# The projection's bias moves to TensorE, ScalarE evicts straight into the residual, and VectorE follows a step later

## The chip, the cores and the metric

The kernel runs on one core of a Trainium2 chip. The metric is the device time of the whole program in microseconds. Work is done by five engines that each run their own queue in order: TensorE (matmuls, called PE in the profile, with its weight loads as PEld), VectorE (DVE), ScalarE (ACT), GpSimd (POOL) and SyncE (SP), which issues DMAs. They meet only through semaphores that one engine raises and another waits for.

## The reference

A transformer block on 4 images of 56x56 tokens with 64 channels:

```python
h = tok(x)                    # shifted-window attention, 4x4 windows, 8 heads, ends in out @ w2.T + b2
h = concat([cls_tok, h], axis=1)              # 3137 rows per image
h = h + attn(layernorm(h))    # linear attention: y = phi (theta^T g) / N, then W, plus its input
h = h + ffn(layernorm(h))     # 8 experts, top 2 by gate score, hidden width 256
```

Linear attention has no softmax, so everything that it needs of the tokens is one 64x64 Gram matrix (with a column of sums) of the normalised rows per image.

## The kernel before, in words

The program has three stages. In the first, 28 groups of windows go through attention; its output, transposed, stays in SBUF as two f16 halves, `o_h` and `o_l`. The third computes the experts for 25 blocks. The change lies in the second, between them.

The second stage works through 25 blocks: 24 of 512 tokens (four rows of 128 tokens by 64 channels, so 128x256 values) and a last one, number 24 (G1), of the 64 tokens left over of each image and the class token. One block goes through these steps, each on a fixed engine:

- `project` on TensorE: twelve matmuls (four times hi x hi, hi x lo, lo x hi) into PSUM bank 0 or 1.
- `ln1` on VectorE (L735): PSUM plus the bias `b2_bc` into `h2`, a buffer of two.
- `keep` on ScalarE (L569): a copy of `h2` into `res`, the residual, which holds all blocks.
- `stats1`, `moments1`, `epsilon1` on VectorE (L301, L307 and L309, L315): four BN_STATS, a small memset and four BN_AGGR, then variance + eps as a tensor_scalar on 128x4 values.
- `ln_rstd` on GpSimd (L319): the power -1/2 of those 128x4 values.
- `normal1` on VectorE (L325): four tensor_scalar instructions, (x - mean) * rstd, each of 128x64 f32 values.
- `ln_high` on ScalarE (L331): the f16 high half of the normalised block. `ln_low` on GpSimd (L335): the low half.
- `turn_gram` on TensorE (L953, L956): four transposes into PSUM and four matmuls into the Gram matrix. `turned1` on ScalarE (L583) evicts the transposes.

On each engine `blocks_of` writes the order: in step s it calls every function of its list, in the list's order, for block s minus the number beside it. Before, VectorE's list is moments 1, normalise 2, epsilon 1, bias addition 0, statistics 0. ScalarE's is turned 3, high 2, keep 0, and GpSimd's is power 1, low 2. Steps 0 to 3 and the last five are written out, those between run in a loop of two steps, in which buffers are addressed by the loop's counter. TensorE's order is written by hand: `project` of block r + 3 and then `turn_gram` of block r. After the stage, VectorE, TensorE and GpSimd build the mixing matrices from the Gram matrices, and GpSimd adds a constant row to `res` (L469).

The semaphores that matter: `h_done` (projection done), `h_ready` (block evicted), `kept` (residual copied), `lveps`, `lrstd`, `lnorm`, `lhi`, `llo` (the layer norm's steps in order).

Of the kernel before, what the change touches and what calls it, by code (L numbers as in the profile page):

```python
# [7 lines left out]
P = 128  # L8
F32 = mybir.dt.float32
F16 = mybir.dt.float16  # L10
# [17 lines left out]
NT = T // P  # L28
# [15 lines left out]
def swin_linattn_moe(nc, x, first, tables, late, ident, cls, f1, fb1, f2, fb2, out):  # L44
    ctx = ExitStack()
    with ctx:
        def sb(name, shape, dt=F32):
            return ctx.enter_context(nc.sbuf_tensor(name, shape, dt))
# [29 lines left out]
        f2_h = sb("f2_h", [P, E * NM, C], F16)  # L78
        f2_l = sb("f2_l", [P, E * NM, C], F16)
        fb2_sb = sb("fb2_sb", [P, E * C], F16)  # L80
        one_rows = sb("one_rows", [P, P], F16)
# [64 lines left out]
        def bank(i, n=1):  # L146
            return ps[:, 512 * i:512 * (i + n)]
# [37 lines left out]
        def o_dst(buf, g, ip):  # L185
# [10 lines left out]
                 "mA mB ends_done ends_copied gram_right mp_sum mp_hi y_done y_ready cadd xa_ready xb_ready gate_done gate_ready "  # L196
                 "gdiff gmax gahead gshift gcount gsel gtotal grec comb_ready cls_in kept vb_done vb_ready gexp "
                 "z_done h_hi h_lo e_done ye_ready yc_ready acc_ready stored0 stored1 fw_load fw_hi fw_lo").split()
# [210 lines left out]
        def _(pool):  # L409
# [39 lines left out]
            def expert_low(g, u):  # L449
                if g < NPIECE - 5:  # L450
# [5 lines left out]

            blocks_of(pool, [(lambda r, u, w, nt: ln_rstd(pool, r + 1, u, w, nt), 1),
                             (lambda r, u, w, nt: ln_low(pool, r + 1, u, w, nt), 2)])


            pool.wait_ge(S["kept"], G1 + 1)
            pool.wait_ge(S["mB"], MB)
# [41 lines left out]
        def _(act):  # L504
# [61 lines left out]
            def keep(r, u, w, nt):  # L566
                act.wait_ge(S["h_ready"], r + 1)
                if w == P:
                    ins = nc.scalar.activation(res[:, bass.ds(r * NT, NT), :], h2[u][:, :, :], ACT.Copy)  # L569
                else:  # L570
                    ins = nc.scalar.activation(res_t[0:TAIL, :, :], h2[u][0:TAIL, :, :], ACT.Copy)
                ins.then_inc(S["kept"], 1)

# [5 lines left out]
            def turned1(r, u, w, nt):  # L579
# [7 lines left out]
                ins.then_inc(S["t_copied"], 1)  # L587
            blocks_of(act, [(turned1, 3), (high1, 2), (keep, 0)])

# [36 lines left out]
        def _(dve):  # L626
# [16 lines left out]
            dve.wait_ge(S["vb_done"], 1)  # L643
            nc.vector.tensor_tensor(b2_bc[:, :], bank(7)[:, 0:C], b2_bc[:, :], ALU.add).then_inc(S["vb_ready"], 1)

            def scores(g, u):
# [73 lines left out]

            dve.wait_ge(S["vb_ready"], 1)
            dve.wait_ge(S["late"], 3 * 16)

            def ln1(r, u, w, nt):
                dve.wait_ge(S["h_done"], r + 1)
                if past(r, 2):
                    dve.wait_ge(S["kept"], r - 1)
                    dve.wait_ge(S["lnorm"], r - 1)
                n = min(w, P if w == P else TAIL)
                src = ps_h[u][0:n, 0:nt * C].rearrange("p (t c) -> p t c", c=C)  # L730
                rows = h2[u][0:w, 0:nt, :]
                if w != P:
                    nc.vector.tensor_copy(rows[n:w], res_t[n:w, :, :]).then_inc(S["cls_in"], 1)
                    dve.wait_ge(S["cls_in"], 1)
                nc.vector.tensor_tensor(rows[0:n], src, b2_bc[0:n, None, :].broadcast_to([n, nt, C]),  # L735
                                        ALU.add).then_inc(S["h_ready"], 1)
# [126 lines left out]
        def _(pe):  # L863
# [65 lines left out]
            pe.wait_ge(S["o_hi"], 2 * AB)  # L929
            pe.wait_ge(S["late"], 3 * 16)  # L930
            for b in range(B):
                nc.tensor.matmul(ps_g[b], x1t_t[:, B * TW:B * TW + P], wpk_h[:, 0:P + 1], start=True, stop=False,
                                 skip_group_check=True)

            def project(r, u, w, nt):
                if past(r, 2):
                    pe.wait_ge(S["h_ready"], r - 1)
                n = P if w == P else TAIL
                for t in range(nt):
                    first = r * T + r // NB * TAIL + t * P if w == P else t * TOK + NB * T  # L940
                    cols = bass.ds(first, n)
                    dst = ps_h[u][0:n, t * C:(t + 1) * C]
                    nc.tensor.matmul(dst, o_h[:, cols], w2_h, start=True, stop=False)
                    nc.tensor.matmul(dst, o_h[:, cols], w2_l, start=False, stop=False)
                    ins = nc.tensor.matmul(dst, o_l[:, cols], w2_h, start=False, stop=True)
                ins.then_inc(S["h_done"], 1)
# [17 lines left out]
            nc.tensor.matmul(right_row, gb_sb, ww_sb, start=True, stop=True).then_inc(S["ends_done"], 1)  # L964
            for r in range(3):
                project(r, r % 2, P, NT)
            pe.wait_ge(S["ends_copied"], 3)
            for b in range(B):
                if b == 0:
                    for u in range(2):  # L970
                        project(u + 3, 1 - u, P, NT)
                        turn_gram(u, u, P, NT, b)
                with pe.Fori(int(b == 0), NB // 2 - 2 * (b == B - 1)) as i:
                    for u in range(2):
                        r = i * 2 + (b * NB + u)
                        project(r + 3, 1 - u, P, NT)
                        turn_gram(r, u, P, NT, b)
            for r in range(G1 - 4, G1):
                if r + 3 <= G1:
                    project(r + 3, (r + 3) % 2, *((P, NT) if r + 3 < G1 else (TW, B)))  # L980
                turn_gram(r, r % 2, P, NT, B - 1)
# [177 lines left out]
```

## Time and profile before

| | |
|---|---|
| Median of 3 runs | 719.44 us (716.12 to 720.83) |
| The profiled execution's own time | 721.62 us |
| Its span | 719.8 us |
| Busy: TensorE, VectorE, ScalarE, GpSimd | 630.3, 599.5, 504.3, 513.5 us |
| Second stage in the span | about 251 to 318 us |

The span runs from the first to the last instruction; 1.8 us of the time lie around it. Busy shares are means over stages with different limits, so the stage that the change touches has to be read by itself. In the rows below, times are microseconds from the span's start unless marked ns.

### The profile page before, as it was taken

To read this page: it belongs to the slowest core of one execution; us is meant where nothing else is said; L and a number is where in the kernel's file an instruction comes from. 1 tells how busy PE (TensorE), PEld (TensorE's weight loads), DVE (VectorE), ACT (ScalarE), POOL (GpSimd) and SP (SyncE) were. 2 spreads that over 40 slices of the span, in tenths; PEclk is the share of its full clock that TensorE was granted. 3 is DMA by queue.
4 is the path that set the end of the run, shared out by engine and by line. 5 is a ranking of instruction groups with operands and counts; after the bars stand their busy time and mean duration, and the time that the engine had idled before them with its cause. 6 is when DMAs were issued, how large, how long until landed. Compare 5 with 4: busy or idle time off the path is not lost.

```text
span 719.8 us, 40430 instructions
## 1 busy us (share of the span) xinstructions
PE 630.3 (88%) x16428; PEld 483.3 (67%) x16428; DVE 599.5 (83%) x1787; ACT 504.3 (70%) x1132; POOL 513.5 (71%) x694
## 2 busy tenths in 40 slices
PE   3698999999999757756999999999999999999995
PEld 2587887888788756644666666666666666666665
DVE  3564677877978399955999999999999999999993
ACT  3665588878976244432788887888878888878884
POOL 5454467757664166632888888888888888888887
PEclk9999967757666555555999999999999999999998
DMA  6122212111200000000000000000000000000000
GB/s 177 30 68 68 68 38 69 40 45 39 63 20 15 4 1 1 0 1 1 10 10 10 8 7 13 9 7 7 7 7 15 7 7 7 7 15 7 9 10 13
DMA packets 22366, 16.97 MB, mean 24 GB/s; under 512 B 14377, under 2 KB 20010, under 8 KB 22314
## 3 DMA queue, kind: packets, MB, share of 16 engines
q1 hardware_dynamic: 22314, 16.27, 8.6%
q8 instruction: 33, 0.54, 0.3%
q14 instruction: 19, 0.16, 0.1%
HBM read 9.84 MB, written 3.21 MB: 18 GB/s over the span
## 4 chain that ended last, share of the span: by engine, by line
PE 34%; POOL 25%; issue 16%; DVE 14%; ACT 7%; POOLq 1%; DMA 1%; SPq 0%; ACTq 0%; DVEq 0%
POOL yc L487 12%; POOL acc L493 10%; PE ps L909 9%; PE ps L922 9%; DVE ln_n L325 4%; PE ps L893 4%; DVE hl L855 2%; POOL xt L335 2%; DVE smax L301 2%; PE ps L874 2%; ACT hh L613 2%; DVE h L735 1%; ACT ye L621 1%; ACT xa L602 1%; PE ps L876 1%
## 5 line engine op out<-in xcount | busy, mean ns | idle before, releaser
L855 DVE SCALAR_TENSOR_TENSOR hl<-ps,hh 128x512 f16<-128x512 f32 (+1 forms) x400 | 258.8, 666 | 6.1 <-ACT hh L613 2.7
L613 ACT ACTIVATE hh<-ps 128x512 f16<-128x512 f32 (+1 forms) x400 | 232.9, 587 | 37.7 <-PE ps L1046 37.2
L1061 PEld LDWEIGHTS ps<-f_h,hh 128*128 128x128 f16 x1600 | 147.4, 98 | 75.7 <-DVE hl L855 38.3
L1061 PE MATMUL ps<-f_h,hh 128*128 128x64 f16 x1600 | 181.9, 193 | 17.5 <-DVE hl L855 17.5
L1063 PE MATMUL ps<-f_h,hl 128*128 128x64 f16 x1600 | 182.0, 193 | 0.0
L1062 PE MATMUL ps<-f_l,hh 128*128 128x64 f16 x1600 | 182.0, 193 | 0.0
L1062 PEld LDWEIGHTS ps<-f_l,hh 128*128 128x128 f16 x1600 | 143.9, 98 | 19.9
L1045 PE MATMUL ps<-xa,w_h 128*128 128x512 f16 (+1 forms) x400 | 151.2, 378 | 0.0
L487 POOL TENSOR_TENSOR yc<-ye,comb 128x256 f32<-128x256 f32 (+1 forms) x200 | 130.5, 652 | 29.0 <-ACT ye L621 11.2
L1046 PE MATMUL ps<-xb,w_l 128*128 128x512 f16 (+1 forms) x400 | 150.9, 377 | 0.0
L1063 PEld LDWEIGHTS ps<-f_h,hl 128*128 128x128 f16 x1600 | 144.2, 98 | 0.0
L493 POOL TENSOR_TENSOR acc<-acc,yc 128x256 f32<-128x256 f32 (+1 forms) x175 | 128.7, 736 | 13.7
L319 POOL TENSOR_TENSOR ln_r<-ln_v,half_neg 128x4 f32<-128x4 f32 (+1 forms) x50 | 50.8, 1016 | 40.3 <-DVE ln_v L315 40.3
L621 ACT ACTIVATE ye<-ps 128x256 f32<-128x256 f32 (+1 forms) x200 | 75.7, 378 | 2.9 <-POOL yc L487 2.1
L529 ACT ACTIVATE spread_buf<-q_s,first_consts 128x448 f16<-128x448 f16 x112 | 65.7, 657 | 15.9 <-DVE q_s L681 15.9
L922 PE MATMUL ps<-px,spread_buf 64*64 64x32 f16 x3136 | 71.8, 195 | 2.7 <-issue 2.7
L909 PEld LDWEIGHTS ps<-k_h,spread_buf 64*64 64x64 f16 x1568 | 67.6, 131 | 9.3 <-issue 9.2
L922 PEld LDWEIGHTS ps<-px,spread_buf 64*64 64x64 f16 x3136 | 68.6, 130 | 3.4 <-issue 2.9
L909 PE MATMUL ps<-k_h,spread_buf 64*64 64x16 f16 x1568 | 70.1, 186 | 0.0
L909 PE MATMUL ps<-k_l,spread_buf 64*64 64x16 f16 x1568 | 69.3, 185 | 0.0
L909 PEld LDWEIGHTS ps<-k_l,spread_buf 64*64 64x64 f16 x1568 | 67.9, 131 | 0.0
L652 DVE SCALAR_TENSOR_TENSOR sc<-ps,score_tables 128x448 f32<-128x448 f32 x28 | 17.5, 625 | 59.5 <-PE ps L909 59.5
(148 smaller groups left out, 1402.2 us busy)
## 6 DMA issues: line engine op xcount, KB each, us to landing
xf<-in_x SPq DMA_DIRECT2D x24, 224.0 KB, 3.7
xv<-xs SPq DMA_DIRECT2D x28, 112.0 KB, 2.0
out_dram<-acc SPq DMA_DIRECT2D x24, 128.0 KB, 2.0
stage<-in_f SPq DMA_DIRECT2D x12, 128.0 KB, 3.2
xf<-in_x SPq DMA_DIRECT2D x8, 112.0 KB, 2.7
stage<-in_fb SPq DMA_DIRECT2D x4, 128.0 KB, 3.3
late_consts<-in_late SPq DMA_DIRECT2D x1, 357.0 KB
score_tables<-in_tables SPq DMA_DIRECT2D x1, 344.0 KB, 5.4
```

The costliest lines, as they stand in the source:

```text
L487: nc.gpsimd.tensor_tensor(yc[0:w, 0:nt, :], ye[e % 2][0:w, 0:nt, :], comb[u][0:w, 0:nt, e:e + 1].broadcast_to([w, nt, C]), ALU.mult).then_ ...
L493: nc.gpsimd.tensor_tensor(acc[u][0:w, 0:nt, :], first, yc[0:w, 0:nt, :], ALU.add).then_inc(S["acc_ready"], 1)
L613: nc.scalar.activation(hh[e % 2][:, m, 0:n], z_src(e, m, n), ACT.Relu).then_inc(S["h_hi"], 1)
L621: nc.scalar.activation(ye[f % 2][0:w, 0:nt, :], y_src(f, w, nt), ACT.Copy).then_inc(S["ye_ready"], 1)
L855: nc.vector.scalar_tensor_tensor(hl[e % 2][:, m, 0:n], z_src(e, m, n), 0.0, hh[e % 2][:, m, 0:n], ALU.max, ALU.subtract).then_inc(S["h_lo" ...
L909: ins = nc.tensor.matmul(ps_s[u % 2][rows, cols], q, k[rows, cols], start=k is k_h, stop=k is k_l)
L922: ins = nc.tensor.matmul(ps_o[u % 2][rows, n * 2 * WIN:(n + 1) * 2 * WIN], v_block(u % 2, rows, n, a), probs, start=k == 0, stop=k == 3)
L1045: nc.tensor.matmul(z_src(e, m, n), w1_h[:, cols], xa[u][:, 0:n], start=True, stop=False)
L1046: nc.tensor.matmul(z_src(e, m, n), w1_l[:, cols], xb[u][:, 0:n], start=False, stop=True).then_inc(S["z_done"], 1)
L1061: nc.tensor.matmul(dst, hi, f2_h[:, f * NM + m, :], start=False, stop=False, skip_group_check=True)
L1062: nc.tensor.matmul(dst, hi, f2_l[:, f * NM + m, :], start=False, stop=False, skip_group_check=True)
L1063: ins = nc.tensor.matmul(dst, lo, f2_h[:, f * NM + m, :], start=False, stop=m == NM - 1, skip_group_check=True)
```

## The change

The bias is split into two f16 halves (`b2_h`, row 0 high, row 32 low) at the program's start. In every block a matmul of `one_rows` (ones in rows 0 and 32) with it opens the PSUM group of 256 columns, and the projection's twelve matmuls accumulate on it. ScalarE's `keep` then evicts PSUM straight to `res` and raises `h_ready`. `ln1`, its buffer in this stage and the semaphores `kept` and `cls_in` are gone. VectorE reads statistics and normalises from `res`. The lists become: VectorE moments 2, statistics 1, epsilon 2, normalise 3; ScalarE keep 0, high 3, turned 4; GpSimd power 2, low 3. TensorE projects block r + 4 ahead of `turn_gram` of block r, where it was r + 3.

```diff
-            blocks_of(pool, [(lambda r, u, w, nt: ln_rstd(pool, r + 1, u, w, nt), 1),
-                             (lambda r, u, w, nt: ln_low(pool, r + 1, u, w, nt), 2)])
-            pool.wait_ge(S["kept"], G1 + 1)
+            blocks_of(pool, [(lambda r, u, w, nt: ln_rstd(pool, r + 1, u, w, nt), 2),
+                             (lambda r, u, w, nt: ln_low(pool, r + 1, u, w, nt), 3)])
             pool.wait_ge(S["mB"], MB)
...
             def keep(r, u, w, nt):
-                act.wait_ge(S["h_ready"], r + 1)
+                act.wait_ge(S["h_done"], r + 1)
                 if w == P:
-                    ins = nc.scalar.activation(res[:, bass.ds(r * NT, NT), :], h2[u][:, :, :], ACT.Copy)
+                    dst, n = res[:, bass.ds(r * NT, NT), :], P
                 else:
-                    ins = nc.scalar.activation(res_t[0:TAIL, :, :], h2[u][0:TAIL, :, :], ACT.Copy)
-                ins.then_inc(S["kept"], 1)
+                    dst, n = res_t[0:TAIL, :, :], TAIL
+                src = ps_h[u][0:n, 0:nt * C].rearrange("p (t c) -> p t c", c=C)
+                nc.scalar.activation(dst, src, ACT.Copy).then_inc(S["h_ready"], 1)
...
-            blocks_of(act, [(turned1, 3), (high1, 2), (keep, 0)])
+            blocks_of(act, [(keep, 0), (high1, 3), (turned1, 4)])
...
+            dve.wait_ge(S["vb_ready"], 1)
+            nc.vector.tensor_copy(b2_h[:, :], b2_bc[:, :]).then_inc(S["vb_ready"], 1)
+            dve.wait_ge(S["vb_ready"], 2)
+            nc.vector.tensor_tensor(b2_h[32:33, :], b2_bc[32:33, :], b2_h[32:33, :], ALU.subtract).then_inc(S["vb_ready"], 1)
...
-            def ln1(r, u, w, nt):
...
+            def kept_rows(r, w):
+                return res[:, bass.ds(r * NT, NT), :] if w == P else res_t[0:w, :, :]
 
             def stats1(r, u, w, nt):
                 dve.wait_ge(S["h_ready"], r + 1)
-                ln_stats(dve, h2[u][0:w, 0:nt, :], u, w, nt)
+                ln_stats(dve, kept_rows(r, w), u, w, nt)
 
             def moments1(r, u, w, nt):
+                if past(r, 2):
+                    dve.wait_ge(S["lnorm"], r - 1)
                 ln_moments(dve, r + 1, u, w, nt)
...
-                ln_normalise(dve, h2[u][0:w, 0:nt, :], r + 1, u, w, nt)
-            blocks_of(dve, [(moments1, 1), (normal1, 2), (epsilon1, 1), (ln1, 0), (stats1, 0)])
+                ln_normalise(dve, kept_rows(r, w), r + 1, u, w, nt)
+            blocks_of(dve, [(moments1, 2), (stats1, 1), (epsilon1, 2), (normal1, 3)])
...
+                nc.tensor.matmul(ps_h[u][0:n, 0:nt * C], one_rows[:, 0:n], b2_h[:, None, :].broadcast_to([P, nt, C]), start=True,
+                                 stop=False, skip_group_check=True)
...
-                        project(r + 3, 1 - u, P, NT)
+                        project(r + 4, u, P, NT)
                         turn_gram(r, u, P, NT, b)
```

VectorE in the second stage, one step in the loop, before. `smax` is the buffer of the statistics, `ln_m` that of the moments, `ln_v` of the variance, `ln_n` of the normalised rows:

```order
L307 MEMSET pad 128x1 [waits lstats]
L309 BN_AGGR ln_m<-smax 128x2 x4
L750 REGISTER_ALU
L325 TENSOR_SCALAR ln_n<-h,ln_m,ln_r 128x64 [waits lrstd,llo]
L325 TENSOR_SCALAR ln_n<-h,ln_m,ln_r 128x64 x3
L315 TENSOR_SCALAR ln_v<-ln_m 128x4 [waits lmean]
L725 REGISTER_ALU
L735 TENSOR_TENSOR h<-ps,first_consts 128x256 [waits lnorm,kept,h_done]
L301 BN_STATS smax<-h 128x6 [waits h_ready]
L301 BN_STATS smax<-h 128x6 x3
```

VectorE now, one step, from the steps written out behind the loop (lines are those of the changed file):

```order
L308 MEMSET pad 128x1 [waits lstats,lnorm]
L310 BN_AGGR ln_m<-smax 128x2 x4
L302 BN_STATS smax<-res 128x6 [waits h_ready]
L302 BN_STATS smax<-res 128x6 x3
L316 TENSOR_SCALAR ln_v<-ln_m 128x4 [waits lmean]
L326 TENSOR_SCALAR ln_n<-res,ln_m,ln_r 128x64 [waits lrstd,llo]
L326 TENSOR_SCALAR ln_n<-res,ln_m,ln_r 128x64 x3
```

The addition is gone, and behind the variance step, which releases GpSimd's power, now stand the four normalise instructions of the block before. In the loop an ISA row (a register step that works out an address) stands ahead of each statistics and normalise instruction:

```order
L316 TENSOR_SCALAR ln_v<-ln_m 128x4 [waits lmean]
L326 ISA [waits lrstd,llo]
L326 TENSOR_SCALAR ln_n<-res,ln_m,ln_r 128x64
L326 ISA
L326 TENSOR_SCALAR ln_n<-res,ln_m,ln_r 128x64
L326 ISA
L326 TENSOR_SCALAR ln_n<-res,ln_m,ln_r 128x64
```

Before, only the eviction's copy and the transposed blocks had such a row in this stage, on ScalarE. ScalarE, one step in the loop, before:

```order
L583 ISA [waits t_done]
L583 ACTIVATE spread_buf<-ps 128x512
L331 ACTIVATE xt<-ln_n 128x4x64 [waits lnorm,g_done]
L567 REGISTER_ALU
L569 ISA [waits h_ready]
L569 ACTIVATE res<-h 128x256
```

And now:

```order
L573 ISA [waits h_done]
L573 ACTIVATE res<-ps 128x256
L331 REGISTER_ALU [waits g_done]
L332 ACTIVATE xt<-ln_n 128x4x64 [waits lnorm]
L584 ISA [waits t_done]
L584 ACTIVATE spread_buf<-ps 128x512
```

The high half no longer stands behind the eviction of a transposed block. On GpSimd the rows are the same as before, power and low half in turn, each one step later.

## Rows read from the trace of the kernel before

**Rows 1.** Second stage: length, busy us of PE, PEld, DVE, ACT, POOL, granted clock:

```profile
262.00:310.00 48.00, 33.77 (x380) 29.61 (x380) 45.45 (x291) 22.92 (x57) 31.38 (x39) 0.50 0.00 1
```

**Rows 2.** Timeline of VectorE over one block: start us, us, what:

```profile
265.57 0.16 DVE L315 TENSOR_SCALAR ln_v<-ln_m 128x4 f32<-128x4 f32 x1
265.78 0.42 DVE L735 TENSOR_TENSOR h<-ps,first_consts 128x256 f32<-128x256 f32 x1
266.24 0.61 DVE L301 BATCH_NORM_STATS2 smax<-h 128x6 f32<-128x64 f32 x4
266.89 0.18 DVE L309 BATCH_NORM_AGGREGATE ln_m<-smax 128x2 f32<-128x6 f32 x1
...
267.18 0.97 DVE L325 TENSOR_SCALAR ln_n<-h,ln_m,ln_r 128x64 f32<-128x64 f32 x4
268.07 0.15 DVE L315 TENSOR_SCALAR ln_v<-ln_m 128x4 f32<-128x4 f32 x1
```

**Rows 3.** Timelines of GpSimd and ScalarE over the same block:

```profile
265.81 1.01 POOL L319 TENSOR_TENSOR ln_r<-ln_v,half_neg 128x4 f32<-128x4 f32 x1 [0.88 <-DVE ln_v L315]
266.78 0.66 POOL L335 TENSOR_TENSOR xt<-ln_n,xt 128x256 f16<-128x256 f32 x1
...
266.23 0.41 ACT L331 ACTIVATE xt<-ln_n 128x256 f16<-128x256 f32 x1
266.53 0.41 ACT L569 ACTIVATE res<-h 128x256 f32 x1
```

**Rows 4.** L325, then L315, in 262:308 and in 345:675: ns min/median/max:

```profile
L325 DVE TENSOR_SCALAR ln_n<-h,ln_m,ln_r x76: 297/302/312, 262.2 to 307.9; 128x64 f32<-128x64 f32 x76
L325 DVE TENSOR_SCALAR ln_n<-h,ln_m,ln_r x84: 298/302/632, 357.4 to 660.9; 128x64 f32<-128x64 f32 x84
L315 DVE TENSOR_SCALAR ln_v<-ln_m x18: 153/156/158, 263.1 to 305.6; 128x4 f32<-128x4 f32 x18
L315 DVE TENSOR_SCALAR ln_v<-ln_m x22: 153/323/335, 348.4 to 665.8; 128x4 f32<-128x4 f32 x22
```

**Rows 5.** Timelines of VectorE and GpSimd at two places of the expert stage:

```profile
599.39 1.30 DVE L325 TENSOR_SCALAR ln_n<-h,ln_m,ln_r 128x64 f32<-128x64 f32 x4
599.79 0.62 POOL L487 TENSOR_TENSOR yc<-ye,comb 128x256 f32<-128x256 f32 x1 [0.17 <-POOL acc L493]
...
529.62 0.32 DVE L315 TENSOR_SCALAR ln_v<-ln_m 128x4 f32<-128x4 f32 x1
529.19 0.73 POOL L493 TENSOR_TENSOR acc<-acc,yc 128x256 f32<-128x256 f32 x1
```

**Rows 6.** Timelines of VectorE and GpSimd at the last block's copy:

```profile
310.83 0.28 DVE L733 COPY h<-res_t 1x256 f32<-1x256 f32 x1
310.86 1.13 POOL L319 TENSOR_TENSOR ln_r<-ln_v,half_neg 128x4 f32<-128x4 f32 x1 [0.87 <-DVE ln_v L315]
```

**Rows 7.** L785 between 370 and 380, its register step on VectorE's queue:

```profile
L785 DVEq FUSED_REGOPS  x1: 86/86/86, 375.3 to 375.3; - x1
```

**Rows 8.** Timeline of TensorE, two blocks:

```profile
262.56 0.61 PE L953 MATMUL ps<-id_h,xt 128*128 128x128 f16 x4 [0.89 <-POOL xt L335]
262.95 0.64 PE L956 MATMUL ps<-xt 128*128 128x129 f16 x4
...
263.99 0.24 PE L945 MATMUL ps<-weights_h,o_l 128*128 128x64 f16 x1
264.99 0.61 PE L953 MATMUL ps<-id_h,xt 128*128 128x128 f16 x4 [0.75 <-POOL xt L335]
...
266.69 0.22 PE L945 MATMUL ps<-weights_h,o_l 128*128 128x64 f16 x1
```

**Rows 9.** Timelines: first and last full normalise group, last Gram matmuls:

```profile
254.68 0.95 DVE L325 TENSOR_SCALAR ln_n<-h,ln_m,ln_r 128x64 f32<-128x64 f32 x4
309.73 0.97 DVE L325 TENSOR_SCALAR ln_n<-h,ln_m,ln_r 128x64 f32<-128x64 f32 x4
317.85 0.62 PE L956 MATMUL ps<-xt 65*128 65x129 f16 x4
```

More of the change, by code:

```diff
@@ L79, in swin_linattn_moe @@
         f2_l = sb("f2_l", [P, E * NM, C], F16)
+        b2_h = sb("b2_h", [P, C], F16)
         fb2_sb = sb("fb2_sb", [P, E * C], F16)
@@ L196, in swin_linattn_moe @@
                  "mA mB ends_done ends_copied gram_right mp_sum mp_hi y_done y_ready cadd xa_ready xb_ready gate_done gate_ready "
-                 "gdiff gmax gahead gshift gcount gsel gtotal grec comb_ready cls_in kept vb_done vb_ready gexp "
+                 "gdiff gmax gahead gshift gcount gsel gtotal grec comb_ready vb_done vb_ready gexp "
                  "z_done h_hi h_lo e_done ye_ready yc_ready acc_ready stored0 stored1 fw_load fw_hi fw_lo").split()
@@ L719, in _ @@
                         (turn, 4), (pairs, 5), (expert_low, 11)], None)
-            dve.wait_ge(S["vb_ready"], 1)
             dve.wait_ge(S["late"], 3 * 16)
-            def ln1(r, u, w, nt):
[L725 to L736, printed above, removed]
+            def kept_rows(r, w):
+                return res[:, bass.ds(r * NT, NT), :] if w == P else res_t[0:w, :, :]
             def stats1(r, u, w, nt):
                 dve.wait_ge(S["h_ready"], r + 1)
-                ln_stats(dve, h2[u][0:w, 0:nt, :], u, w, nt)
+                ln_stats(dve, kept_rows(r, w), u, w, nt)
             def moments1(r, u, w, nt):
+                if past(r, 2):
+                    dve.wait_ge(S["lnorm"], r - 1)
                 ln_moments(dve, r + 1, u, w, nt)
@@ L930, in _ @@
             pe.wait_ge(S["late"], 3 * 16)
+            pe.wait_ge(S["vb_ready"], 3)
             for b in range(B):
@@ L942, in project @@
                     dst = ps_h[u][0:n, t * C:(t + 1) * C]
-                    nc.tensor.matmul(dst, o_h[:, cols], w2_h, start=True, stop=False)
-                    nc.tensor.matmul(dst, o_h[:, cols], w2_l, start=False, stop=False)
-                    ins = nc.tensor.matmul(dst, o_l[:, cols], w2_h, start=False, stop=True)
+                    nc.tensor.matmul(dst, o_h[:, cols], w2_h, start=False, stop=False, skip_group_check=True)
+                    nc.tensor.matmul(dst, o_h[:, cols], w2_l, start=False, stop=False, skip_group_check=True)
+                    ins = nc.tensor.matmul(dst, o_l[:, cols], w2_h, start=False, stop=True, skip_group_check=True)
                 ins.then_inc(S["h_done"], 1)
@@ L964, in _ @@
             nc.tensor.matmul(right_row, gb_sb, ww_sb, start=True, stop=True).then_inc(S["ends_done"], 1)
-            for r in range(3):
+            for r in range(4):
                 project(r, r % 2, P, NT)
@@ L970, in _ @@
                     for u in range(2):
-                        project(u + 3, 1 - u, P, NT)
+                        project(u + 4, u, P, NT)
                         turn_gram(u, u, P, NT, b)
@@ L975, in _ @@
                         r = i * 2 + (b * NB + u)
-                        project(r + 3, 1 - u, P, NT)
+                        project(r + 4, u, P, NT)
                         turn_gram(r, u, P, NT, b)
             for r in range(G1 - 4, G1):
-                if r + 3 <= G1:
-                    project(r + 3, (r + 3) % 2, *((P, NT) if r + 3 < G1 else (TW, B)))
+                if r + 4 <= G1:
+                    project(r + 4, r % 2, *((P, NT) if r + 4 < G1 else (TW, B)))
                 turn_gram(r, r % 2, P, NT, B - 1)
```

## The prediction

> **What bounds the kernel now.** I read the page's 40 slices first: VectorE and TensorE are nearly full at both ends of the span and sag in between, and the diff touches only that middle, the 25 blocks of projection, layer norm and Gram matrix from 251 to 318 us. So the table by stretch comes next: there VectorE is busy 45.45 of 48 us, TensorE 33.77 at a granted clock of 0.50 (its lower level, 1.2 GHz), GpSimd 31.38, ScalarE 22.92 [rows 1]. The timeline of one block then shows what sets the pace: VectorE starts the bias addition L735 at 265.78 and ends the same cycle with the next variance step at 268.07, 2.50 us after the one at 265.57 [rows 2]. Its row is back to back: addition 0.46, statistics 0.65, aggregate 0.29, normalise 0.89, variance plus epsilon 0.21, counted start to start; 2.50.
>
> A second chain closes in the same 2.50 us, and it decides the forecast. GpSimd starts its power (L319) 0.08 after VectorE's variance step ends (265.73 to 265.81), takes 1.01, and follows at once with the low half (L335), 0.66, to 267.44 [rows 2, 3]. The first normalise starts at 267.18, while L335 still runs, and ends at about 267.48, just behind it.
>
> The table of durations tells why that matters. In this stage all 76 normalise instructions last 297 to 312 ns and the variance step 153 to 158. In the expert stage the same two shapes reach 632 and 335 ns, the variance step with a median of 323 [rows 4]. The timeline there shows the reason: four normalise instructions take 1.30 us instead of 0.97, and GpSimd's L487 lies in the middle of them, 599.79 to 600.41 [rows 5]. The group ends at 600.69; less 0.22 for its last instruction, the one that GpSimd got ahead of ended 0.05 behind L487. A variance step under L493 lasts 0.32 and ends 0.02 behind it, at 529.94 [rows 5]. So a VectorE tensor_scalar on f32 in SBUF and a GpSimd instruction exclude each other, and whoever comes second waits to the other's end. It works both ways: the copy L733 is of the same kind, and the power that started 0.03 after it took 1.13 instead of 1.01 [rows 6]. BN_STATS, BN_AGGR and the addition from PSUM lie under the power in every block and lose nothing [rows 2, 3]. The order of the kernel before puts GpSimd's power beside just those three.
>
> The Trainium skill (SBUF: State Buffer, section Who interferes with whom) has this as an exclusive lock on the port pair that VectorE and GpSimd share, held for the whole instruction. By that rule the power would hold a normalise instruction too, which gives the loop of 2.84 us below; the holds in [rows 4, 5] agree with it, and no row shows a tensor_scalar that starts under a power.
>
> **The change, part by part.** *Bias addition off VectorE.* It takes 0.46 of the 2.50 us [rows 2]. In its place ScalarE evicts PSUM to `res` once, where it copied h2 to `res` before (0.41, [rows 3]); 128x256 either way, so ScalarE's work stays at some 1.43 of a block. The statistics are one step behind the eviction, which covers it.
>
> *Register work.* `res` is addressed by the loop's counter, so each of the eight statistics and normalise instructions in the loop now has an ISA step ahead of it. The one such step on VectorE in the trace takes 86 ns, from 375.3, and its instruction starts at 375.4 [rows 7]. Statistics follow each other by 0.13 ((0.61-0.21)/3), normalise by 0.22 ((0.97-0.30)/3) [rows 2]. Fully hidden it costs nothing; fully shown (0.165 apart for statistics, 0.15 before the first normalise, 0.09 for counters) 0.38. VectorE alone would need aggregate 0.29, statistics 0.52, variance 0.15, normalise with a drained pipe behind it (the aggregate now waits for `lnorm` of the instruction just before it) 1.01: 1.97 us, with register work 1.97 to 2.35. I take 2.10, since most of it runs under the engine's own instructions.
>
> *Bias on TensorE.* One more matmul of 256 columns a block. Four transposes of 128 columns take 0.39 start to start (262.56 to 262.95), so 256 columns about 0.21 at this clock. A block of TensorE is 1.48 (262.56 to 264.04) and becomes 1.69, or 1.96 where register steps spread the projection (264.99 to 266.74 is 1.75) [rows 8]. It fits under 2.10; were TensorE to set the pace, 1.96 would still be less than now.
>
> *Order.* VectorE now runs, per step: aggregate, statistics, variance, normalise. GpSimd runs power, low half as before. The power is released by the variance step, and what follows that step on VectorE is no longer the addition but the four normalise instructions. That is the collision. One loop, from the end of a variance step:
> - power starts at 0.08, waits some 0.07 for the first normalise that already runs (0.12 was paid behind the copy [rows 6]), and ends at 0.08 + 0.07 + 1.01 = 1.16;
> - the second normalise ends 0.05 later, as in [rows 5], the third and fourth 0.22 each: 1.66;
> - ScalarE's high half: 0.03 to start, 0.41: 2.10 [rows 3];
> - GpSimd's low half: 0.07 to start, 0.65: 2.82. Meanwhile VectorE did aggregate and statistics (done at about 2.5) and stands at the next variance step, a tensor_scalar as well, which ends 0.02 after GpSimd, as in [rows 5]: 2.84.
>
> So 2.84 us per block against 2.50, +0.34. Both ends: if the power does not hold VectorE at all, normalise ends at 1.0, high half 1.44, low half 1.51 to 2.16, variance 2.2; if it also gets ahead of the first normalise, 2.84 + 0.22 = 3.06. I take 2.84, because every GpSimd instruction that the trace shows over a tensor_scalar held it to its end. The register steps then cost nothing, as VectorE waits anyway.
>
> *Start and end.* Between the end of the first normalise group (254.68 + 0.95 = 255.63) and that of block 22 (309.73 + 0.97 = 310.70) lie 22 blocks of 2.503 [rows 9]. Start: the first eviction comes 0.2 later behind the bias matmul, the pipeline is one step longer, and the power of block 1 lies over the first normalise: group 0 ends at 256.9, +1.3 (without the hold 256.2, +0.6). End: from 310.70 to the last Gram matmul (317.85 + 0.62 = 318.47) there are 7.8 us, in which the last high half stands behind the eviction of a transposed block. In the new order it does not; power, low half, normalise, high, low, transposes and Gram are about 6.2 by the same durations, -1.6 (without the hold 5.3, -2.5).
>
> *The rest.* The split of b2 is two small VectorE instructions among the start-up work, before the first scores can come; a copy of 256 columns takes 0.28 [rows 6], so 0 to 0.6, and I take 0. `kept` and `cls_in` vanish; GpSimd waited for `mB` behind `kept` anyway: nothing. From 318.5 on all engines run the same rows; nothing is added there, and the lead of four blocks only makes TensorE's results wait.
>
> **Sum.** 22 x 0.337 = +7.4, start +1.3, end -1.6: +7.1. The profiled execution took 721.62 (span 719.8 and 1.8 around it), 2.2 above the median of the runs, 719.44. So 728.7 for an execution like it, and **726.5** against the median, +1.0%.
>
> **Rivals.**
> *The power holds nobody.* For it: it reads and writes only 128x4 values in its 1.01 us, so its accesses may be brief, and the only tensor_scalar-like case shows it as the one who waits [rows 6]. Against: L335 and L487 hold to the end. Then the loop is power 1.09, or normalise and high half 1.44, low half, variance: 2.2. 22 x -0.30 = -6.7, start +0.6, end -2.5: -8.6, **711**. Chance 0.23.
> *VectorE alone sets the pace.* That needs the low half, too, to miss the variance step; against it stands the 323 ns median of [rows 4]. 2.10 us: 22 x -0.40 = -8.9, +0.6, -2.8: -11, **708**. Chance 0.07.
> *GpSimd gets ahead of all four.* Were the register steps (0.15 before the first normalise) to make it late, the power would be granted first and four normalise instructions would follow it: 3.06, 22 x 0.56 = +12.2 and -0.3 at the ends: **731**. It decides where the first normalise starts more than 0.2 after the variance step. Chance 0.08.
> *Nothing moves.* One of the holds is shorter than counted and the loop comes to 2.5 again: 22 x 0, ends -0.3 to -1: **719**. Chance 0.09.
> Forecast as above, loop 2.7 to 2.95, time 723 to 729.5: chance 0.53.
>
> **How the numbers follow.** About 1% (7.2 us) is what a measurement of this kernel can tell from no change; the runs before spread over 716.12 to 720.83. The forecast straddles that line: 0.26 of its 0.53 lies within, 0.27 above. Faster: 0.15 of the first rival's 0.23 (711 is 1.2% down) and the second's 0.07: 0.22. Same: 0.26 + 0.08 + 0.09 = 0.43. Slower: 0.27 + 0.08 = 0.35. The range takes in the forecast, the first rival and the unmoved case, and leaves out the second rival, most of the third and a little of the tails: 710 to 730. The likeliest case alone is 723 to 729.5.
>
> **What would show it.** Right: in the new profile the second of four normalise instructions lasts over 0.8 us instead of 0.30, the variance step about 0.3 to 0.45, and the distance between powers is 2.8. The first rival: normalise stays at 0.30 and the distance is 2.2. The register steps show as statistics more than 0.13 apart. I am wrong at the root if the normalise instructions lie free of the power, for instance because `lrstd` or `llo` holds them elsewhere, or if TensorE's block, with the bias, passes 2.5.

## The result, and the profile after

The changed kernel took 709.78 us (median of 4 runs, 708.21 to 713.32) where the kernel before, on the same chip, took 720.13 (716.12 to 721.94): a ratio of 0.986, interval 0.982 to 0.990. That is 10.4 us faster, against a forecast of 726.5 in a range of 710 to 730. It lies just outside the range and on the other side of no change. The profiled execution took 708.51 us, with a span of 706.6. Every ratio leaves out executions over 1.5% above the fastest of the same kernel (one in the first kernel of experiment 3, two in the last of experiment 7), while the medians take in all.

The second stage runs here from 246.0 (its first matmul) to 305.5 (the end of the last Gram matmul), 59.57 us, where it was 248.5 to 318.5, 69.95 us. The stage after it, from the last Gram matmul to the span's end, takes 401.06 where it took 401.37. The stage ahead of it ends 2.6 us earlier, though nothing in it changed but the split of the bias: over the profiled executions of this study the second stage starts between 244.4 and 256.1, and it is there that a kernel's runs scatter. So the second stage alone gives -10.38, which is what the medians give.

The table by stretch, then a stretch of its loop on VectorE, GpSimd and ScalarE, all of the changed kernel. First the stretch (columns as in [rows 1]):

```profile
262.00:300.00 38.00, 28.32 (x361) 22.91 (x359) 36.42 (x257) 22.23 (x54) 30.06 (x37) 0.86 0.00 1
300.00:310.00 10.00, 6.06 (x48) 4.74 (x48) 4.59 (x16) 2.89 (x7) 2.92 (x4) 0.50 0.01 2
```

VectorE's timeline, the counterpart of [rows 2]:

```profile
264.81 0.38 DVE L316 TENSOR_SCALAR ln_v<-ln_m 128x4 f32<-128x4 f32 x1
265.10 0.97 DVE L326 TENSOR_SCALAR ln_n<-res,ln_m,ln_r 128x64 f32 x4
...
266.23 0.38 DVE L310 BATCH_NORM_AGGREGATE ln_m<-smax 128x2 f32<-128x6 f32 x4
266.52 0.57 DVE L302 BATCH_NORM_STATS2 smax<-res 128x6 f32 x4
267.01 0.27 DVE L316 TENSOR_SCALAR ln_v<-ln_m 128x4 f32<-128x4 f32 x1
```

GpSimd's and ScalarE's, the counterpart of [rows 3]:

```profile
265.27 1.01 POOL L320 TENSOR_TENSOR ln_r<-ln_v,half_neg 128x4 f32<-128x4 f32 x1
266.60 0.65 POOL L336 TENSOR_TENSOR xt<-ln_n,xt 128x256 f16<-128x256 f32 x1 [0.33 <-ACT xt L332]
...
266.11 0.42 ACT L332 ACTIVATE xt<-ln_n 128x256 f16<-128x256 f32 x1 [0.92 <-DVE ln_n L326]
266.43 0.58 ACT L584 ACTIVATE spread_buf<-ps 128x512 f16 x1
267.25 0.38 ACT L573 ACTIVATE res<-ps 128x256 f32 x1 [0.24 <-PE ps L943]
```

The four normalise instructions start at 265.10 and end at 266.07. GpSimd's power runs from 265.27 to 266.28: it starts while the first of them runs and lies over the other three from start to end. The four take 0.97 together, as before. The loop is then normalise to 266.07, ScalarE's high half 266.11 to 266.53, the low half 266.60 to 267.25, and the variance step, which starts at 267.01 and ends only at 267.28, 0.03 behind the low half. The variance step before it ended at 265.19: 2.09.

The durations, in 262:300 (ns min/median/max), the counterpart of [rows 4] and of [rows 7]:

```profile
L326 DVE TENSOR_SCALAR ln_n<-res,ln_m,ln_r x72: 300/306/315, 263.0 to 299.4; 128x64 f32 x64, 128x64 f32<-128x64 f32 x8
L326 DVEq FUSED_REGOPS  x64: 57/57/75, 262.9 to 294.6; - x64
L316 DVE TENSOR_SCALAR ln_v<-ln_m x18: 266/382/443, 262.8 to 298.4; 128x4 f32<-128x4 f32 x18
```

None of 72 normalise instructions was held. Each of the 18 variance steps was, by GpSimd's low half: 266 to 443 ns, where they took 153 to 158 [rows 4]. Where the steps are written out, behind the loop, the pieces slip against each other and the low half meets the normalise group (timelines of VectorE and GpSimd):

```profile
299.41 0.30 DVE L326 TENSOR_SCALAR ln_n<-res,ln_m,ln_r 128x64 f32<-128x64 f32 x1
...
300.24 1.43 DVE L326 TENSOR_SCALAR ln_n<-res,ln_m,ln_r 128x64 f32<-128x64 f32 x4
...
300.30 0.65 POOL L336 TENSOR_TENSOR xt<-ln_n,xt 128x256 f16<-128x256 f32 x1 [0.36 <-ACT xt L332]
300.90 1.00 POOL L320 TENSOR_TENSOR ln_r<-ln_v,half_neg 65x4 f32<-65x4 f32 x1
```

The group takes 1.43 instead of 0.97. The low half, 300.30 to 300.95, lies over its start, and the power, 300.90 to 301.90, over the rest of it. The 0.46 more is the low half's: an instruction held from 300.24 to about 301.0 lasts 0.76, 0.46 over 0.30, and for the power nothing is left.

TensorE's block, the counterpart of [rows 8], and the two ends of the stage, that of [rows 9] (first normalise group, last Gram matmuls):

```profile
265.22 0.49 PE L951 MATMUL ps<-id_h,xt 128*128 128x128 f16 x4 [0.83 <-POOL xt L336]
265.50 0.64 PE L954 MATMUL ps<-xt 128*128 128x129 f16 x4
265.93 0.42 PE L935 MATMUL ps<-b_h,one_rows 128*128 128x256 f16 x1
...
266.90 0.21 PE L943 MATMUL ps<-weights_h,o_l 128*128 128x64 f16 x1
267.38 0.60 PE L951 MATMUL ps<-id_h,xt 128*128 128x128 f16 x4 [0.27 <-POOL xt L336]
...
252.45 1.00 DVE L326 TENSOR_SCALAR ln_n<-res,ln_m,ln_r 128x64 f32<-128x64 f32 x4 [0.24 <-POOL ln_r L320]
304.91 0.62 PE L954 MATMUL ps<-xt 65*128 65x129 f16 x4
```

Group 0 of the normalised blocks ends at 253.45 and group 22 at 299.71 (the 0.30 at 299.41 is its last instruction): 46.26 us for 22 blocks, **2.103 each**, where it was 2.503. Counted from the stage's first matmul, group 0 ends at +7.49, where it was +7.10. From group 22 to the last Gram matmul are 5.82 us, where they were 7.77. The difference: 22 x -0.400 = -8.80, +0.39, -1.95, in sum -10.36.

### The profile page after: what moved, and what is told of

It is laid out like the page before. It is cut to its first block, busy times and chain, and to the rows that moved or that the text cites. A ratio compares the mean times of both kernels' runs of the same rounds, so it can differ in the third digit from the quotient of the medians.

```text
span 706.6 us, 40604 instructions
## 1 busy us (share of the span) xinstructions
PE 625.1 (88%) x16453; PEld 477.2 (68%) x16453; DVE 591.3 (84%) x1763; ACT 504.7 (71%) x1132; POOL 513.4 (73%) x694
## 4 chain that ended last, share of the span: by engine, by line
PE 36%; POOL 21%; issue 17%; DVE 15%; ACT 7%; POOLq 1%; DMA 1%; DVEq 1%; SPq 0%; ACTq 0%
POOL yc L487 10%; PE ps L917 9%; PE ps L904 9%; POOL acc L493 8%; DVE ln_n L326 4%; DVE hl L850 4%; PE ps L888 4%; ACT hh L614 2%; PE ps L869 2%; POOL xt L336 2%; ACT ye L622 2%; ACT xa L603 1%; DVE smax L302 1%; PE ps L1044 1%; PE ps L870 1%
## 5 line engine op out<-in xcount | busy, mean ns | idle before, releaser
L487 POOL TENSOR_TENSOR yc<-ye,comb 128x256 f32<-128x256 f32 (+1 forms) x200 | 130.1, 650 | 29.3 <-ACT ye L622 11.4
L493 POOL TENSOR_TENSOR acc<-acc,yc 128x256 f32<-128x256 f32 (+1 forms) x175 | 128.6, 735 | 13.7
L904 PEld LDWEIGHTS ps<-k_h,spread_buf 64*64 64x64 f16 x1568 | 65.1, 128 | 8.8 <-issue 8.7
L332 ACT ACTIVATE xt<-ln_n 128x256 f16<-128x256 f32 (+1 forms) x50 | 20.8, 417 | 69.2 <-DVE ln_n L326 69.2
L904 PE MATMUL ps<-k_h,spread_buf 64*64 64x16 f16 x1568 | 67.7, 184 | 0.0
L904 PE MATMUL ps<-k_l,spread_buf 64*64 64x16 f16 x1568 | 66.9, 183 | 0.0
```

What stands on the lines that cost most here:

```text
L487: nc.gpsimd.tensor_tensor(yc[0:w, 0:nt, :], ye[e % 2][0:w, 0:nt, :], comb[u][0:w, 0:nt, e:e + 1].broadcast_to([w, nt, C]), ALU.mult).then_ ...
L493: nc.gpsimd.tensor_tensor(acc[u][0:w, 0:nt, :], first, yc[0:w, 0:nt, :], ALU.add).then_inc(S["acc_ready"], 1)
L904: ins = nc.tensor.matmul(ps_s[u % 2][rows, cols], q, k[rows, cols], start=k is k_h, stop=k is k_l)
```

## The experiments

What is called loop below is worked out in the same way for each kernel: from the end of normalise group 0 to that of group 22, over 22. Ratios are to the kernel before, run on the same chip. The line numbers of each kernel are its own.

### 1. Is it the kind of instruction or its place?

The power's place on GpSimd is taken by a product of 128x256 f32 values, which streams through SBUF as the low half does. The reciprocal deviation is left out (it is the constant 1.0), and nobody's data depend on the product.

```diff
+        def stream(pool, m, u, w, nt):
+            pool.wait_ge(S["lveps"], m)
+            pool.wait_ge(S["lrstd"], m - 1)
+            nc.gpsimd.tensor_tensor(h2[1][:, :, :], h2[0][:, :, :], h2[0][:, :, :], ALU.mult).then_inc(S["lrstd"], 1)
...
-            blocks_of(pool, [(lambda r, u, w, nt: ln_rstd(pool, r + 1, u, w, nt), 2),
+            blocks_of(pool, [(lambda r, u, w, nt: stream(pool, r + 1, u, w, nt), 2),
                              (lambda r, u, w, nt: ln_low(pool, r + 1, u, w, nt), 3)])
```

> The changed kernel, but in the second stage GpSimd's power is replaced by a product over 128x256 f32 values in SBUF (0.73 us where it ran before, against 1.01), and the normalise step multiplies by 1.0 instead of the reciprocal deviation, which is left out there. Theory of the kind: an instruction that reads and writes all the time holds normalise to its end, the power with its 128x4 values does not; then normalise ends 0.5 later, the loop is about 2.6 us and the time 12 us longer, 722, although GpSimd has less to do. Theory of the place: nothing that starts once normalise runs can hold it; then 2.10 and 710 as without the edit.

Measured: 717.84 us, ratio 0.997 (0.994 to 0.999), loop 2.434. VectorE, GpSimd, and the durations in 262:300:

```profile
279.32 0.27 DVE L316 TENSOR_SCALAR ln_v<-ln_m 128x4 f32<-128x4 f32 x1
279.50 1.35 DVE L331 TENSOR_SCALAR ln_n<-res,ln_m,ln_r 128x64 f32 x4
...
279.74 0.61 POOL L326 TENSOR_TENSOR h<-h 128x256 f32<-128x256 f32 x1 [0.18 <-DVE ln_v L316]
...
L331 DVE TENSOR_SCALAR ln_n<-res,ln_m,ln_r x63: 300/302/677, 262.5 to 299.8; 128x64 f32 x63
```

The product starts within 0.08 of where the power started (here 0.15 behind the variance step's end, the power 0.08) and is over in 0.61 instead of 1.01, and yet the normalise group takes 1.35 instead of 0.97. So it is the kind: the expectation had that right and the size too large (2.6 and 722). The forecast's own sum, with a holder of 0.61 in place of 1.01, gives 2.84 - 0.40 = 2.44; 2.434 was measured. Its arithmetic came out right for an instruction that holds. The power isn't one.

### 2. A longer power

If the power held VectorE for a part of its length that 128x4 values are too few to show, a longer one would show it. Each variance is raised to the power twice, side by side, so that the instruction covers 128x8 values.

```diff
-            nc.gpsimd.tensor_tensor(ln_r[u][0:w, 0:nt], ln_v[u][0:w, 0:nt], half_neg[0:w, 0:nt],
+            nc.gpsimd.tensor_tensor(ln_r[u][0:w, 0:nt, :], ln_v[u][0:w, 0:nt, None].broadcast_to([w, nt, 2]),
+                                    half_neg[0:w, 0:nt, None].broadcast_to([w, nt, 2]),
                                     ALU.pow).then_inc(S["lrstd"], 1)
```

> The changed kernel with GpSimd's power over 128x8 values instead of 128x4, each twice. A look at how long a power is and whether normalise runs through it. Theory that a power holds nobody however long it runs: normalise stays at 0.30 us under it, and GpSimd's own length sets the block (over 2.1 if the power takes over 1.4). Theory that its hold grows with its values and hides at 128x4: single normalise instructions of 0.5 us and more under it.

Measured in one run: 726.58 us, loop 2.340; the stage after this one also has the longer power and took 7.9 us more (408.96 against 401.06), the second stage took 6.6 more (66.12 against 59.57), and the rest of its time, 3.6 us, is the stage ahead, where a kernel's runs scatter. The rows that matter (timelines, then durations in 262:300):

```profile
275.39 0.97 DVE L327 TENSOR_SCALAR ln_n<-res,ln_m,ln_r 128x64 f32 x4
275.56 1.65 POOL L320 TENSOR_TENSOR ln_r<-ln_v,half_neg 128x8 f32<-128x8 f32 x1
...
L327 DVE TENSOR_SCALAR ln_n<-res,ln_m,ln_r x65: 298/303/305, 261.9 to 299.7; 128x64 f32 x65
L316 DVE TENSOR_SCALAR ln_v<-ln_m x16: 545/600/647, 263.1 to 298.5; 128x4 f32<-128x4 f32 x16
```

The power of 1.65 starts 0.17 into the group of 0.97 and outlasts it, and none of 65 instructions passes 305 ns. The loop has become GpSimd's own, 1.65 + 0.65 and two starts, and the low half, 0.65, stretches the variance step to 0.55 to 0.65.

### 3. Is it the data path or the order?

The changed kernel with everything of the new path (bias matmul, eviction by ScalarE, statistics from `res`), but with the lists, the steps and the lead of the kernel before:

```diff
-            blocks_of(pool, [(lambda r, u, w, nt: ln_rstd(pool, r + 1, u, w, nt), 2),
-                             (lambda r, u, w, nt: ln_low(pool, r + 1, u, w, nt), 3)])
+            blocks_of(pool, [(lambda r, u, w, nt: ln_rstd(pool, r + 1, u, w, nt), 1),
+                             (lambda r, u, w, nt: ln_low(pool, r + 1, u, w, nt), 2)])
...
-            blocks_of(act, [(keep, 0), (high1, 3), (turned1, 4)])
+            blocks_of(act, [(turned1, 3), (high1, 2), (keep, 0)])
...
-            blocks_of(dve, [(moments1, 2), (stats1, 1), (epsilon1, 2), (normal1, 3)])
+            blocks_of(dve, [(moments1, 1), (normal1, 2), (epsilon1, 1), (stats1, 0)])
...
-                        project(u + 4, u, P, NT)
+                        project(u + 3, 1 - u, P, NT)
```

> The new data path (bias by a matmul, ScalarE evicts to the residual, VectorE reads it there) with the old order: lags 1 and 2, the old lists, a lead of three blocks. Theory of the order: the statistics of a block now wait for ScalarE's eviction, which stands behind the high half of the same step, so one VectorE step is aggregate 0.29, normalise 0.97, high half and eviction 0.87, statistics 0.6: 2.7 us a block against 2.50, some 5 us over the kernel before, 725. Theory that the 0.46 us taken off VectorE are the gain by themselves: 2.05 to 2.1 a block, 710.

Measured: 737.45 us, ratio 1.021 (1.012 to 1.030), loop 3.119. Slower than either expectation. VectorE, then ScalarE:

```profile
276.87 0.16 DVE L316 TENSOR_SCALAR ln_v<-ln_m 128x4 f32<-128x4 f32 x1
278.02 0.60 DVE L302 BATCH_NORM_STATS2 smax<-res 128x6 f32 x4 [0.99 <-ACT res L573]
...
276.69 0.60 ACT L584 ACTIVATE spread_buf<-ps 128x512 f16 x1 [1.93 <-PE ps L951]
277.18 0.41 ACT L332 ACTIVATE xt<-ln_n 128x256 f16<-128x256 f32 x1
277.49 0.38 ACT L573 ACTIVATE res<-ps 128x256 f32 x1
```

VectorE waits 0.99 here for the eviction, and the eviction stands in ScalarE's list behind the transposed block, for which ScalarE has waited 1.93. So the next kernel changes one more thing, ScalarE's list, to `[(keep, 0), (high1, 2), (turned1, 3)]`:

> The new data path with the old lags, which took 3.12 us a block, but ScalarE's list is eviction, high half, transposed block. If the eviction behind the two others is what makes that order slow, a block falls to 2.5 to 2.7; if it is the lead of three blocks on TensorE and the old lags, it stays above 3.

Measured in one run: 716.94 us, loop 2.506. The wait for the eviction is gone, and what VectorE then waits for is the power of the same step (VectorE, then GpSimd):

```profile
275.49 1.18 DVE L326 TENSOR_SCALAR ln_n<-res,ln_m,ln_r 128x64 f32 x4 [0.23 <-POOL ln_r L320]
276.58 0.16 DVE L316 TENSOR_SCALAR ln_v<-ln_m 128x4 f32<-128x4 f32 x1
276.65 0.59 DVE L302 BATCH_NORM_STATS2 smax<-res 128x6 f32 x4
...
275.29 0.66 POOL L336 TENSOR_TENSOR xt<-ln_n,xt 128x256 f16<-128x256 f32 x1
```

The low half starts as soon as the power ends and lies over the group's first instruction, so the group takes 1.18 and not 0.97. So without VectorE's addition (0.46 a block) the loop is what it was, 2.506 to 2.503. The gain of 0.40 a block comes only with the normalise, and the steps behind it, one step later: the power then has a whole step's time, and its end is no longer in the chain. That step was not tried with each list changed by itself.

### 4. The lead of four blocks

The changed kernel with `project` three blocks ahead, the rest as changed.

> The changed kernel with a lead of three blocks again, all else as changed. Theory that TensorE was never late: 2.10 a block, 710. Theory that the lead pays for the later step: low half, transposes and Gram, the next projection, eviction, statistics, variance and normalise must then close in two steps, 5.4 us at TensorE's lower clock, so 2.7 a block (2.3 at the upper clock): 714 to 723.

Measured: 741.01 us, ratio 1.029 (1.024 to 1.033), loop 3.501. I had put it at most at 2.7. ScalarE, GpSimd and TensorE over one turn:

```profile
277.01 0.38 ACT L573 ACTIVATE res<-ps 128x256 f32 x1 [2.40 <-PE ps L943]
277.29 0.41 ACT L332 ACTIVATE xt<-ln_n 128x256 f16<-128x256 f32 x1
...
277.78 0.65 POOL L336 TENSOR_TENSOR xt<-ln_n,xt 128x256 f16<-128x256 f32 x1 [1.81 <-ACT xt L332]
...
278.56 0.60 PE L951 MATMUL ps<-id_h,xt 128*128 128x128 f16 x4 [1.68 <-POOL xt L336]
...
279.39 0.42 PE L935 MATMUL ps<-b_h,one_rows 128*128 128x256 f16 x1
```

It is a closed ring: the eviction, behind it in ScalarE's list the high half, the low half, the turn and the Gram matmuls, behind these on TensorE the projection, and then the next eviction, a loop of 3.50. With the fourth block ahead, the projection that ScalarE needs stands one turn earlier on TensorE. It isn't a refinement: it is what opens the ring that the high half, taken a step later, would close. With the high half at its old step, the second kernel of experiment 3 has the same order on ScalarE and the same lead of three, and its loop is 2.506.

### 5. TensorE's bias matmul

It is left out, so the output lacks the projection's bias.

```diff
-                nc.tensor.matmul(ps_h[u][0:n, 0:nt * C], one_rows[:, 0:n], b2_h[:, None, :].broadcast_to([P, nt, C]), start=True,
-                                 stop=False, skip_group_check=True)
...
-                    nc.tensor.matmul(dst, o_h[:, cols], w2_h, start=False, stop=False, skip_group_check=True)
+                    nc.tensor.matmul(dst, o_h[:, cols], w2_h, start=True, stop=False, skip_group_check=True)
```

> The changed kernel without the bias matmul of each block; the output lacks the projection's bias. In the changed kernel the loop of stage two is 2.10 us, set by normalise, high half, low half and variance step, and TensorE's block is busy for some 1.6 us of it at a granted clock of 0.86 in 262:300. Theory A (TensorE has slack): the loop stays at 2.10 us within 0.03, the time within 1 us of the changed kernel's (709 to 711), and n0 and the end change by under 0.3 us. Theory B (TensorE shares in setting the pace, through the bias matmul of 0.28 us at the upper clock): the loop shortens by 0.05 to 0.28 us and the time by 1 to 6 us. On the clock: if it is the bias matmul that keeps it up in stage two, the granted clock falls back towards 0.50 there and the loop can get longer; if it is the shorter loop, the clock stays at 0.8 or above.

Measured: 711.31 us, ratio 0.985 (0.981 to 0.989), loop 2.103, the stage 59.36 us against 59.57. TensorE has slack, and the bias is free. The stretch of its loop (its second stage starts 10 us later than that of the changed kernel):

```profile
272.00:310.00 38.00, 28.14 (x348) 23.50 (x345) 36.45 (x257) 22.41 (x54) 30.04 (x36) 0.72 0.00 1
```

The granted clock is 0.72 where the changed kernel had 0.86, and the loop is the same to 1 ns. So from 0.72 to 0.86 the clock doesn't move the loop, and the higher clock isn't where the gain came from.

### 6. The variance step, the last one held

With the variance step held by the low half in every block, what if it stands on ScalarE, at the head of its list, as an activation with eps as its bias?

```diff
-            blocks_of(dve, [(moments1, 2), (stats1, 1), (epsilon1, 2), (normal1, 3)])
+            blocks_of(dve, [(moments1, 2), (stats1, 1), (normal1, 3)])
...
-            blocks_of(act, [(keep, 0), (high1, 3), (turned1, 4)])
+            blocks_of(act, [(lambda r, u, w, nt: act_epsilon(act, r + 1, u, w, nt), 2), (keep, 0), (high1, 3), (turned1, 4)])
```

> The changed kernel with the variance step of the second stage on ScalarE instead of VectorE. If the loop normalise, high half, low half, held variance step sets the 2.10 us, that loop is open now and VectorE alone is left with 1.85 to 1.9 a block: 22 x 0.2 = 4 to 5 us faster, 705. If VectorE was the bound anyway, with register work, only the 0.15 of the step itself go: 2.0, 707 to 708. If neither, 710.

Measured: 707.26 us, ratio 0.982 (0.977 to 0.987), loop 1.983. The 0.12 a block is less than the 0.38 taken off VectorE. Part of the hold moves on to the first normalise: steps of 2.07 and 1.90 alternate, and in the longer ones the group takes 1.04. What else lengthens them was not followed. The same edit in the third stage as well:

> As the kernel with the variance step on ScalarE, and the same in the third stage: there it lasts 0.32 us on VectorE in the median, held by GpSimd, once a block. If VectorE's share of the third stage is on the path, up to 25 x 0.32 = 8 us are to be had; if GpSimd's chain of product and sum sets that stage, nothing: 0 to 8 us under the 707 of the second stage alone, I expect 1 to 3.

Measured: 733.06 us, ratio 1.013 (1.008 to 1.019). The second stage is as good (loop 1.984), but the third takes 425.2 us instead of 401.1. Its waits, ScalarE and then VectorE in 340:680 (in total, times, longest):

```profile
ACT hh L621 <- PE ps L1051: 24.2, 84, 0.4
ACT ln_v L321 <- DVE ln_m L311: 14.4, 21, 0.8
...
DVE hl L857 <- ACT hh L621: 27.1, 22, 1.2
```

There VectorE's aggregate comes late in a long list, and ScalarE stands still for it with everything queued behind: 21 waits, 14.4 us. Among what is queued are the high halves of the experts' hidden values (`hh`), which VectorE needs next, so VectorE, busy 323.7 of 330 us of this stage in the changed kernel, now waits 27.1 us for them, about 1.2 a block. The changed kernel has neither wait in this window, and VectorE's alone covers the stage's 24 us. It was a miss: I had looked at the length of the moved step (0.30 us) and not at the queue that it was put into.

### 7. The register steps

The last kernel (variance step on ScalarE in both stages), with VectorE's steps of the second stage written out, so that their addresses are constants:

```diff
-            with engine.Fori(2, G1 // 2) as i:
-                for u in range(2):
-                    step(i * 2 + u, u)
+            if unrolled:
+                for s in range(4, G1):
+                    step(s, s % 2)
+            else:
+                with engine.Fori(2, G1 // 2) as i:
+                    for u in range(2):
+                        step(i * 2 + u, u)
...
-            blocks_of(dve, [(moments1, 2), (stats1, 1), (normal1, 3)])
+            blocks_of(dve, [(moments1, 2), (stats1, 1), (normal1, 3)], True)
```

> The kernel before this one, and VectorE's steps of the second stage written out instead of a loop, so that no register step stands ahead of statistics and normalise. If the 1.98 us a block with the variance step on ScalarE are VectorE with its register work, a block falls to 1.85 to 1.9 and the time by 2 to 3 us; if the loop over high half, low half and a held normalise sets them, it stays at 1.95 to 1.98.

Measured: 730.82 us, ratio 1.013 (1.007 to 1.018), loop 1.931 against 1.984. The eight register steps and the counters cost 0.053 a block where nothing else hides them.

The best of all these, the variance step on ScalarE in the second stage alone, was then run once more, and with VectorE's steps written out beside it:

> The changed kernel with the variance step of stage two on ScalarE, once more, beside the version with VectorE's steps written out, in five rounds. Ratio to the kernel before 0.980 to 0.984, as the first time (0.982); loop 1.98 us. If the first result came from the chip of that day, it falls back to the changed kernel's 0.986 or above.

> The changed kernel with the variance step of stage two alone on ScalarE, and VectorE's steps of stage two written out, so that no address is worked out by register steps. The earlier pair of kernels that differed only by the writing out gave 1.98 against 1.93 us a block. Theory A (register work on VectorE costs 0.05 us a block): loop 1.93, stage two 55.5 us, 1.2 us below the kernel with the variance step on ScalarE alone, 705 to 706.5 where that one gives 707. Theory B (the difference was the profiled execution's own scatter): the same as that kernel within 0.5 us. Neither expects stage three to change, since it keeps the variance step on VectorE.

Measured: again 706.21 us, ratio 0.980 (0.975 to 0.985), loop 1.984; written out, 706.17, ratio 0.977 (0.973 to 0.982), loop 1.929, the stage 55.51 us against 56.72. Both are faster than the kernel before. Against the changed kernel the traces show the second stage 2.9 and 4.1 us shorter; the ratios point the same way, but the first one's interval overlaps the changed kernel's (0.982 to 0.990), and the second's ends where that one begins. Between the two the traces show the 1.2 us and the times don't: the intervals overlap, since the first stage scatters by more. In the version written out (VectorE, GpSimd, ScalarE):

```profile
275.24 0.57 DVE L303 BATCH_NORM_STATS2 smax<-res 128x6 f32<-128x64 f32 x4
275.73 1.14 DVE L332 TENSOR_SCALAR ln_n<-res,ln_m,ln_r 128x64 f32<-128x64 f32 x4
...
275.49 0.65 POOL L342 TENSOR_TENSOR xt<-ln_n,xt 128x256 f16<-128x256 f32 x1 [0.28 <-ACT xt L338]
276.16 1.01 POOL L326 TENSOR_TENSOR ln_r<-ln_v,half_neg 128x4 f32<-128x4 f32 x1
...
276.90 0.42 ACT L338 ACTIVATE xt<-ln_n 128x256 f16<-128x256 f32 x1
```

The low half, to 276.14, now lies over the first normalise (group 1.14 instead of 0.97), and the power over the rest costs nothing. The ring is low half, rest of the normalise group, high half.

## Why the prediction was wrong

**The step that failed** is the one under *Order*: "the second normalise ends 0.05 later", behind the power, and the bound taken for it. I took 2.84 over 2.2 because every GpSimd instruction that the trace showed over a tensor_scalar held it. Those instructions were three, all of 128x256 values (L335, L487, L493), while the power is of 128x4. And only two of the three had stretched anything in the rows: under L335 the first normalise lasts its usual 0.30 and merely ends 0.05 behind it. That BN_STATS, BN_AGGR and the addition lose nothing under the power I took for a property of those three; it fits a power that holds nobody just as well. I carried a rule from streaming instructions to one that works 1.01 us on four values per partition. The one row with the power in it [rows 6] showed it as the one that waits, and even that isn't general: of 25 powers in the second stage of the changed kernel, 23 of which start beside a running normalise, the longest takes 1.046. The 72 normalise instructions of the changed kernel, experiment 1 (kind, not place) and experiment 2 (length doesn't matter) settle that this power holds no normalise instruction. The Trainium skill (SBUF: State Buffer, section Who interferes with whom) has the lock held for the whole instruction. The product of 0.61 us and the low half of 0.65 agree with it, the powers of 1.01 and 1.65 don't, and here the measurement decides. Whether it is the operation or the 128x4 shape that lets VectorE through was not tried.

**The other steps.** What came was the first rival, which I had given 0.23, with its pieces at: loop 2.103 for 2.2, start +0.39 for +0.6, end -1.95 for -2.5, so -10.4 for -8.6. Its loop was sized 0.1 too long in one term: I let the normalise group end 1.0 after the variance step, and it ends at 0.88 (265.19 to 266.07), because its first instruction starts 0.09 ahead of the variance step's end, and the register steps don't delay it. The rest of that sum holds: high half, low half, and the variance step held to 0.03 behind it.

**VectorE alone** was put at 2.10, and 2.10 was measured, but for another reason: in the loop VectorE's instructions are back to back only because the variance step is stretched by the low half, from 0.15 to 0.38. That the number agreed was luck. With the step taken off VectorE (experiment 6) the loop is 1.98.

**Register work.** 57 ns a step, where [rows 7] had one of 86, and 0.053 a block all told (experiment 7), where I had 0 to 0.38 and chose 0.13 over 1.97. The statistics still follow each other by 0.12 ((0.57 - 0.21)/3).

**TensorE.** Forecast 1.69 to 1.96 a block, from the first transpose to the last projection matmul; at 265.22 to 267.11 it is 1.89 with the clock partly at its lower level. That it fits under the loop holds, and experiment 5 shows it.

**Bias split, third stage, vanished semaphores.** All at nothing, and the third stage's 401.06 against 401.37 agrees. The split can't be told from the scatter of the first stage.

**The range.** Its lower end lay 1 us under the first rival's 711 and cut off the second's 708, though the first rival's loop was itself a sum with 0.1 to spare in it. The chance of 0.22 for faster was too low as well: the rows that decided the sign were all of another shape than the instruction in question, which is nearer to even than to one in four.

## What to carry to other kernels

Before a hold seen between two engines is carried to a new pair, look for a row in which the very instruction is the holder, or give both answers like chances: here 128x256 instructions of 0.6 us held VectorE and a 128x4 power of 1.0 to 1.65 us did not. Taking work off the busiest engine gave nothing (2.506 for 2.503) as long as the chain through the other engines stayed as long; the gain came with the later step, and only with the lead that keeps the ring between evictor and projector open (3.50 without it). An instruction moved to another engine is priced by who stands behind it in that engine's queue, not by its own length.

## What the runs showed of the hardware

- GpSimd's power of 128x4 f32 values takes 1.01 us, of 128x8 1.65, and VectorE's tensor_scalar instructions run under it at 0.30, as if it weren't there. A product of 128x256 (0.61) and the low half (0.65) stop them to their end. So the engines of this kernel meet not only through semaphores, but also in these holds, which no semaphore shows.
- TensorE's granted clock in this stage was 0.50, its lower level, through 262:300 before. In the changed kernel it was 0.86 in the same stretch, on average between the levels, with TensorE busy 28.32 us of 38 where it was busy 26.90 of 38 at the lower clock, and in the stretch behind it 0.50 again. With the lead of three, busy 19.82 of 38, it was 0.50. The bias matmul takes 0.42 at the lower level (experiment 4's row). Between 0.86 and 0.72 the loop stayed at 2.103 (experiment 5).
- An eviction from PSUM to SBUF by ScalarE takes 0.38 for 128x256, where the copy from SBUF to SBUF took 0.41 [rows 3].
